# Statistics of later batches ahead of the first rotation, and front jobs over five PSUM banks

**Profile.** The page is one execution under the profiler, slowest core; times in us unless marked ns, Lnnn a source line. Parts: engine busy times, 40 slices in busy tenths (PEclk is TensorE's granted clock), DMA queues, the critical chain, the costliest instruction groups (busy, mean ns, idle before and its releaser), DMA issues. The chain is left out here.

```text
span 1498.6 us, 45273 instructions
## 1 busy us (share of the span) xinstructions
PE 1404.8 (94%) x17868; PEld 930.3 (62%) x17868; DVE 1215.5 (81%) x2717; ACT 1036.8 (69%) x2010; POOL 1154.2 (77%) x667
## 2 busy tenths in 40 slices
PE   4899999999999999999999999999999999899985
PEld 1366666666666656666666656666666566599764
DVE  7788888888788898888889899888888997765456
ACT  2677777778777877778777767777777676534334
POOL 5588887978787878988787978898879888543464
PEclk8799999999999999999999999999999999999997
DMA  5444444633233324333333323333332252143121
GB/s 169 117 114 142 142 142 123 179 111 97 63 90 84 79 72 108 81 83 81 90 82 94 83 68 97 81 83 79 79 89 61 69 182 62 46 131 90 45 57 55
DMA packets 104081, 142.31 MB, mean 95 GB/s; under 512 B 16960, under 2 KB 51520, under 8 KB 103488
## 3 DMA queue, kind: packets, MB, share of 16 engines
q1 hardware_dynamic: 100800, 133.13, 32.6%
q0 software_dynamic: 3072, 6.30, 1.4%
HBM read 20.49 MB, written 24.38 MB: 30 GB/s over the span
## 5 line engine op out<-in xcount | busy, mean ns | idle before, releaser
L1250 ACT ACTIVATE probs<-psum 128x512 f32<-128x512 f32 x1024 | 614.5, 603 | 251.8 <-PE psum L966 250.9
L2013 POOL TENSOR_TENSOR probs_lo<-probs 128x1024 f16<-128x1024 f32 x299 | 651.3, 2183 | 154.7 <-ACT probs L1250 151.0
L985 PE MATMUL psum<-cv,probs 128*128 128x66 f16 x4096 | 476.3, 193 | 7.8 <-DVE probs_lo L1580 4.8
L987 PE MATMUL psum<-cv,probs 128*128 128x64 f16 x4096 | 475.9, 193 | 0.0
L989 PE MATMUL psum<-cv,probs_lo 128*128 128x66 f16 x4096 | 474.7, 192 | 0.0
L1544 DVE CUSTOM_DVE_ANT_0 scan_out<-psum,ahead 128x512 f16<-128x512 f32 x512 | 346.9, 686 | 131.5 <-PE psum L858 120.0
L987 PEld LDWEIGHTS psum<-cv,probs 128*128 128x128 bf16 x4096 | 380.4, 97 | 110.2 <-issue 2.3
L985 PEld LDWEIGHTS psum<-cv,probs 128*128 128x128 bf16 x4096 | 385.4, 97 | 68.7 <-DVE probs_lo L1580 5.3
L964 PE MATMUL psum<-q_both,k_twice 128*128 128x512 f16 x1024 | 388.4, 379 | 3.5 <-ACT probs L1250 3.2
L966 PE MATMUL psum<-q_max,k_ones 65*128 65x512 f16 x1024 | 390.6, 381 | 0.0
L989 PEld LDWEIGHTS psum<-cv,probs_lo 128*128 128x128 f16 x4096 | 380.0, 98 | 0.0
(11 more groups left out here) (221 smaller groups left out, 1812.0 us busy)
## 6 DMA issues: line engine op xcount, KB each, us to landing
t_swapped<-t_sin SPq DMA_DIRECT2D x248, 128.0 KB, 2.0
k_twice<-qk_hi SPq DMA_DIRECT2D x128, 128.0 KB
slots<-oacc SPq DMA_DIRECT2D x25, 512.0 KB, 3.1
q_lone<-qk_hi SPq DMA_DIRECT2D x64, 128.0 KB, 2.3
q_both<-qk_hi SPq DMA_DIRECT2D x64, 128.0 KB
q_both<-qk_lo SPq DMA_DIRECT2D x64, 128.0 KB
q_max<-qk_hi SPq DMA_DIRECT2D x64, 128.0 KB
k_ones<-qk_lo SPq DMA_DIRECT2D x64, 128.0 KB
```

Of the source, the lines that this page charges most:

```text
L985: pe.matmul(acc, high[:, q * P:(q + 1) * P, 1], v[:, 0:VLO], start=opens, stop=False, skip_group_check=True)
L987: pe.matmul(acc[:, 0:DH], high[:, q * P:(q + 1) * P, 1], v[:, VLO:VW], start=False, stop=False, skip_group_check=True)
L1250: act.activation(probs[s % 4][:, i, :], score_ps[tile % SCORE_BANKS], ACT.Exp, scale=SCALE).then_inc(probs_done, 1)
L2013: pool.tensor_tensor(probs_lo[s % 4][:].rearrange("p a n -> p (a n)"), p, p.bitcast(BF16).rearrange("p (n two) -> p n two", two=2)[:, :, 1 ...
```

**Timings so far.**

| what | value |
|---|---|
| time, median of 3 runs | 1489.52 us (1485.62 to 1489.63) |
| profiled execution: its time, its span | 1500.58 us, 1498.6 us |
| PE busy, ACT, DVE, POOL | 94%, 69%, 81%, 77% of the span |
| PE busy in 40 slices (37.5 us each), tenths | 4899999999999999999999999999999999899985 |
| granted TensorE clock in the same slices | 8799999999999999999999999999999999999997 |
| scan on VectorE (L1544), 128x512 | 686 ns each, 512 of them |
| look-ahead on ScalarE (L1238), 128x512 | 596 ns each, 512 of them |

**Task.**

```python
x = x + _layernorm(_L0_attn_ref(_layernorm(x), ...))   # 16 heads of 64, rotary q and k, softmax over 1024 keys
x = x + _layernorm(_L0_ffn_ref(_layernorm(x), ...))    # 8 experts, top 2, SiLU gate
```

**Patch.** The jobs in front of the attention, other than the turns, take turns over five banks (3 to 7) and not over three. On VectorE the statistics and moments of the last batch stand ahead of the first rotation; the variances follow after the tenth scan; the inverses stand at the end of group 0. On ScalarE the second square root stands behind the last look-ahead of the front.

```diff
+ATTENTION_JOBS = [job for g in range(GROUPS) for s in range(STEPS) for _, job in jobs_in(g, s)]
+FRONT_BANKS = JOB_BANKS + 2
+def place_jobs():
+    banks, before, last, turn = {}, {}, {}, 0
+    for k, job in enumerate(FRONT_JOBS + ATTENTION_JOBS):
+        ring = FRONT_BANKS if k < len(FRONT_JOBS) and job[0] != "turn" else JOB_BANKS
+        at = turn % ring
+        turn = at + 1
+        banks[job], before[job], last[at] = at, last.get(at), job
+    return banks, before
+BANK_OF, BEFORE = place_jobs()
...
-        bank = [psum[:, SCORE_BANKS + i] for i in range(JOB_BANKS)]
+        bank = [psum[:, SCORE_BANKS + i] for i in range(FRONT_BANKS)]
...
             front_deviations(1)
             for m in range(TILES):
                 look_ahead(0, m)
-                if m == 3:
-                    front_deviations_again(1)
...
             for m in range(TILES + 4, SCANS):
                 look_ahead(0, m)
+            front_deviations_again(1)
             for g in range(GROUPS):
                 attend(g)
...
+                    if g == 0 and s == STEPS - 1:
+                        front_inverses(1)
...
             split_rows(0)
+            front_statistics(range(3 * TILES, B * TILES)).then_inc(ln_stats, 1)
+            front_moments(1)
             dve.wait_ge(tables_in, 16 * len(tables))
             for j in range(4):
                 rotate(0, j)
...
             rotate(1, 0)
             key_difference(0)
             rotate(1, 1)
-            front_statistics(range(3 * TILES, B * TILES)).then_inc(ln_stats, 1)
-            front_moments(1)
             rotate(1, 2)
             rotate(1, 3)
-            front_variances(1)
             for m in range(TILES):
                 scan(0, m)
                 if m == 4:
                     key_difference(1)
-                if m == 5:
-                    front_inverses(1)
             take_maxima(0, 0)
             for m in range(TILES, SCANS):
                 scan(0, m)
+                if m == TILES + 1:
+                    front_variances(1)
             take_maxima(0, 1)
```

More of the change, by code:

```diff
@@ L166 @@
 FRONT_JOBS = FRONT_PROJ[0] + FRONT_PROJ[1] + FRONT_SCANS[0] + FRONT_TURNS[:1] + FRONT_SCANS[1] + FRONT_TURNS[1:]
-IN_ORDER = FRONT_JOBS + [job for g in range(GROUPS) for s in range(STEPS) for _, job in jobs_in(g, s)]
-BANK_OF = {job: k % JOB_BANKS for k, job in enumerate(IN_ORDER)}
-BEFORE = {job: IN_ORDER[k - JOB_BANKS] if k >= JOB_BANKS else None for k, job in enumerate(IN_ORDER)}
+ATTENTION_JOBS = [job for g in range(GROUPS) for s in range(STEPS) for _, job in jobs_in(g, s)]
[9 more added lines that the diff above has]
+BANK_OF, BEFORE = place_jobs()
 def dve_steps(g):
```

**Effect.** About level: a run takes 0.24% less time than it did.

The changed kernel takes 1483.02 us (median of 20 runs, 1478.31 to 1487.78) against 1486.06 us (20 runs, 1483.55 to 1494.68) for the kernel before. The ratio is 0.9976, with a 95% interval of 0.9967 to 0.9986: faster by 0.24%, which is 3.5 us (the two medians differ by 3.0 us). The profiled execution of the kernel before (1500.58 us) was 14.5 us above that kernel's median, so the two spans (1498.6 and 1481.0 us) are not compared; what follows compares stretches at the start of the traces. The 17.6 us between the spans lie behind the attention, which ended at the same time in both traces.

A forecast was written before the change was run, and what follows sets the result against it. TensorE was taken to bound the kernel from the first attention group to the end. Gains of 2.0 + 1.5 + 0.8 = 4.3 us before the first scores gave 1489.5 - 4.3 = 1485.2 us, between 1481.5 and 1488.2.

The forecast's parts named there:

- within 0.3%: Whole kernel: time within 0.3% of the kernel before, chance 0.50, beside 0.46 for faster and 0.04 for slower.
- The statistics go into VectorE's pause ahead of the first rotation and overrun it by 0.4 us: Front: statistics (1.63 us) and moments (1.69 us) fill VectorE's 2.95 us pause; rotations start 0.4 us later.
- VectorE is then no longer what holds the first scan, 2.0 us: Front: first scan at 37.5 instead of 39.5, following the q_lone transfer, one matmul and one look-ahead; 2.0 us gained.
- Eight scans in 6.6 us instead of 8.1, by five banks, 1.5 us: First half: with five banks, two low-clock matmuls or the look-ahead buffer ring set the pace; 1.5 us gained.
- The second half 0.8 us: Second half of the scans: keeps the turn and four ScalarE splits, now has the variances on VectorE; 0.8 us gained.
- The inverses in the first group can cost up to 0.7 us: First attention group: the inverses placed there can cost up to 0.7 us; not in the 4.3 us sum.
- Everything behind moves by as much: From the first attention group to the end: TensorE runs in order, so an earlier front should move everything equally.
- The way to end slower: Statistics overrun, slow GpSimd's rotation; square root and inverses land at group 0's start, ending it 3 us later: 1492.5 us.

**Why the prediction was right on the direction and somewhat high on the size.**

Forecast were 4.3 us off a time of 1489.5, that is 1485.2 us between 1481.5 and 1488.2, with even odds of "within 0.3%". Measured were 1483.02 us, a gain of 3.0 us between medians and 0.24% (3.5 us) by the ratio. The measured time lies in the range, and the gain within 0.3%, which had the highest chance. Part of the closeness in absolute time is luck: with 20 runs the kernel before has a median of 1486.06 us and not the 1489.5 that the sum started from.

**The main cause of the gain** is that the front ends 3.4 us earlier: the first scores started at 54.07 us and not 57.50. Of this 2.1 us is an earlier first scan (37.39 against 39.51), 0.5 us the first eight scans (7.49 against 7.99 us), and 0.8 us what follows up to the scores (9.19 against 10.00). Two things bring it: the variances no longer hold VectorE ahead of the first scan, and TensorE waits 0.5 us and not 3.5 for a PSUM bank that VectorE still reads. Five banks alone, with all else as before, made the first scores start 2.5 us earlier; the moves alone, with three banks, 3.2 us at a higher TensorE clock, of which 1.1 us was left at the end of the first group. The two are not additive. At the end of the first group five banks alone were 3.4 us ahead of the kernel before, the whole change 2.5 and 3.7 us in its two profiles: by that mark it isn't shown that the moves add anything to the banks. Each part alone lowered the time beyond its interval (ratios 0.9968 and 0.9965). In the repeated times no variant stands clearly apart from the change (ratios 0.9961 to 0.9972 beside its 0.9976 and 0.9977, with intervals 0.2% to 0.4% wide; the lowest, 0.9949, with the key difference later, ends at 0.9969), so the split rests on the traces.

- *The statistics go into VectorE's pause ahead of the first rotation and overrun it by 0.4 us: right.* The first rotation started 0.33 us later.
- *VectorE is then no longer what holds the first scan, 2.0 us: right in size (2.12, and 2.57 in a second profile), but which part does it was left open.* With the statistics back in their old place the first scan started at 16.3 us after the first projection, against 16.05 and 15.6 with the change and 18.2 before. What brought it forward is the deferral of the variances, which took 1.84 us just ahead of the first scan (37.67 to 39.51), the last of their three operations 1.19 us, held beside GpSimd. In the change VectorE idled 2.61 us before the first scan, so most of the 3.3 us of statistics could have stayed: the first scan came 0.3 to 0.7 us later with them in their old place, and the first scores no later (32.3 us, against 32.7 and 31.6). That the move of the statistics gains anything is not shown.
- *Eight scans in 6.6 us instead of 8.1, by five banks, 1.5 us: this step failed by size.* It measured 0.5 us (7.49 us). The pace was as forecast (the scans start 0.85 us apart from 37.39 to 40.78 us), but the sum gave no time to the key difference that VectorE carries out between the fifth and the sixth scan. At its old 0.69 us it would have found room. By starting the scans 2 us earlier the change moved it under GpSimd's last rotation: it took 1.43 us. Put two scans later in the order it took 0.69 us again, and the eight scans took 6.55 us. That is the 1.5 us of the forecast, and five banks are what it takes: with three banks, a key difference of 0.78 us and the same granted clock (0.83 and 0.84) the eight scans took 7.87 us.
- *The second half 0.8 us: right (0.81 us), but that is one profile, and partly luck:* in a second profile of the change it was 1.5 us (8.47 us). The forecast gave no working for this term, and no run says what sets it.
- *The inverses in the first group can cost up to 0.7 us, left out of the sum: it should have been a term.* The three operations took 0.7 us in the front and 2.3 us in group 0 (91.20 to 93.46), and group 0 became 0.9 us longer. With the inverses put into the front's last pause it was 0.7 us shorter again; the other 0.2 us stay open. With this term at 0.7 and the failed one at 0.5 the sum is 2.0 + 0.5 + 0.8 - 0.7 = 2.6 us, beside the 2.5 us (3.7 in the second profile) by which the change was ahead at the end of group 0. Most of the parts were read from the first of these traces, so the sum is bookkeeping and no proof.
- *Everything behind moves by as much: not shown to the end.* From the first scores to the end of the ninth group, some 390 us after the first projection, the lead fell from 3.45 to 1.7 us (in the second profile from 4.59 to 2.95 us). At the end of the attention (1304.34 us before, 1304.43 in the change) the first profile had no lead left, and the second 1.7 us. There is one profile of the kernel before, so the traces don't say how much of this is the change and how much differs between executions; the gain of 3.0 us is in the medians, and its cause is read from the front.
- *The way to end slower* (statistics slow GpSimd's rotation, scores no sooner) did not come about: GpSimd's first rotation started 0.29 us later (26.75 against 26.46) and took the same 2.68 us for two.

The failed size and the term left out are one thing: a VectorE operation whose two inputs lie in SBUF started while a GpSimd operation ran that had begun shortly before, and ended soon after it. The key difference started at 41.40 beside a rotation that ended at 42.28 and was done at 42.83; the third inverse started at 91.75 beside a GpSimd operation that ended at 93.50 and was done at 93.54. The scans, which read PSUM and one SBUF tile, kept 0.69 us beside the same rotations. The Trainium skill, "SBUF — State Buffer", section "Who interferes with whom", states just this: "A DVE instruction with two SBUF inputs contends with a GpSimd instruction that reads SBUF", and the later to issue blocks until the other ends. The trace agrees (1.43 and 1.79 us beside GpSimd, 0.69 and 0.18 without). By that rule both new places had a price.

**What to carry to other kernels.**

When work is moved, each operation behind it meets another neighbour: look up in the trace what GpSimd will be doing where a VectorE operation with two SBUF inputs will land, and price it by the end of GpSimd's operation and not by its own length. Put small operations of this kind where GpSimd waits too. If two moves both take work from ahead of the same wait, one may be enough: compare the idle time that appears there (2.61 us here) with what was taken away. And gains at the same stage need not add: here the first scores came 2.5 us earlier by the banks alone, 3.2 us by the moves alone, and 3.4 us (4.6 in a second profile) by both. So try each part of a change alone before keeping all of it.

**What the runs showed of the hardware.**

- A VectorE operation on only 24 columns took 1.79 us (0.18 alone) beside GpSimd in group 0, and the one started 0.22 us ahead of it (at 91.53, just before GpSimd's next operation began at 91.61) took its usual 0.18. What decides the time is when it starts, and not how large it is.
- The granted TensorE clock in the front differs between executions of one program: 0.69 and 0.69, then 0.80 and 0.79, in the two stretches of scans. With three banks it was 0.80 and 0.96 there, and then 0.69 in the first 10 us of scores where the others had 0.83 or more. What was won at the first scores (3.20 us) was down to 1.14 us one group later. In this kernel an early start in the front is judged at the end of the first group, not at its beginning.
